# Rounding the experts' inner layer to half precision: every expert on DVE instead of every second one on ACT

## Chip, cores and metric

The kernel runs on the 8 NeuronCores of one Trainium2 chip. Every core runs the same program on its own columns of the data, and no core waits for another. The metric is the time on the device in microseconds of the slowest core. The engines of a core run side by side and meet only at semaphores: PE multiplies matrices, DVE and ACT work element by element, POOL does small side work, SP issues transfers.

## Reference

Patches of an image are embedded, text is appended, two LSTM layers run over the sequence with a residual, and a mixture of experts with a residual ends the network. The change touches the experts alone. For every token `x`, with 4 groups of 8 experts (128 inputs, 512 inner, 128 outputs):

```
z = _layernorm(x, ln_g, ln_b)
for g in range(G):
    iw = _topk_gate(z @ wg_inner[g], EK, E)
    moe = jnp.zeros_like(z)
    for e in range(E):
        h = jax.nn.relu(z @ W1[g, e] + b1[g, e])
        moe = moe + iw[:, e:e + 1] * (h @ W2[g, e] + b2[g, e])
    y = _layernorm(z + moe, gln_g[g], gln_b[g])
    out = out + gw[:, g:g + 1] * y
```

## The kernel before

The program has three parts: `make_tokens` (embedding), `lstms`, and from about 1318 us on `mixture`. A core's tokens are cut into 8 tiles of 116 (`NTILE`, `TT`), and each tile goes through all 32 experts (`NEXP`), so `mixture` has 256 expert steps, called n = 0 to 31 within a tile. A float32 matrix product is made of three float16 products: every operand is split into a high part (rounded to float16) and a low part (what the rounding left).

One expert takes these steps, each named by its function and line:

- `up` (PE, L1113): 12 matmuls of `z` by the first weights into the PSUM bank `pH[n % 4]`.
- `hidden` (ACT, L1185): four activations add the bias, apply relu and write `hid[n % 4]` in float32, 128 x 464.
- the high part `hidp[.., 0, ..]`, a copy of `hid` with rounding to float16. For odd n ACT does it directly behind its four activations (L1190). For even n DVE does it in `high` (L1358).
- `low` (DVE, L1364): `hid` minus the high part, to float16.
- `down` (PE, L1125): 12 matmuls of `hidp` by the second weights into `pO[n % 2]`.
- `mix` (DVE, L1374): adds `pO` times the gate's weight to `moe`.

The order on each engine is written out in Python loops and nothing reorders it. `AHEAD` is 3. At step n, PE issues `up(n+3)`, then `down(n)`; ACT issues `hidden(n+3)`; DVE issues `high(n+3)` if that expert is even, a piece of `head` (the norm and the gate of the next tile), `mix(n)`, `low(n+3)`, and a piece of `end` (the group's layer norm). `down(n)` waits for `low(n)` and for `mix(n-2)`, which frees its half of `pO`. `hid` and `hidp` have four buffers (`DEPTH`), so `hidden(n+3)` waits for `low(n-1)`. With every new group, at n = 0, 8, 16 and 24, PE also multiplies the second biases into `pB` (L1146), and DVE begins the group's sum with it (L1397).

In tile 0 there is more: the weights of all but the first six experts still come in through `stage` and are split there, 26 chunks with one ACT instruction (`split_high`, L1155) and one DVE instruction (`split_low`, L1225) each. They are issued at the start of a step, and `up` and `down` wait for them.

Of the kernel before, what the change touches and what calls it, by code (L numbers as in the profile page):

```python
# [848 lines left out]
def mixture(nc, own, ident, LAT, ln_g, ln_b, wg_group, wg_inner, W1, b1, W2, b2, gln_g, gln_b, out, NTILE, stage, ew1, ew2,  # L849
# [11 lines left out]
    NGATE = G + 1  # L861
    NEXP = G * E
    DEPTH = 4
    ON_ACT = (1, 3, 5, 7)
    NEND = 7
    NCH = 2 * NEXP // CH
    AHEAD = DEPTH - 1
# [4 lines left out]
    with ExitStack() as ctx:  # L872
# [123 lines left out]
        def there(m):  # L996
            return m + 1 + DEPTH
# [153 lines left out]
        def _(act):  # L1151
# [27 lines left out]
            def hidden(t, n):  # L1179
# [7 lines left out]
                ins.then_inc(hid_ready, 1)  # L1187
                if n % 8 in ON_ACT:
                    act.wait_ge(hid_ready, there(m))
# [19 lines left out]
        def _(dve):  # L1209
# [145 lines left out]
            def high(t, n):  # L1355
                if n % 8 not in ON_ACT:
                    dve.wait_ge(hid_ready, there(t * NEXP + n))
                    nc.vector.tensor_copy(hidp[:, n % DEPTH, 0, :, :], hid[:, n % DEPTH, :, :]).then_inc(hid_high[1], 1)  # L1358

            def low(t, n):  # L1360
                on_act = n % 8 in ON_ACT
                mine = [k for k in range(NEXP) if (k % 8 in ON_ACT) == on_act]
                dve.wait_ge(hid_high[0 if on_act else 1], t * len(mine) + mine.index(n) + 1)
                nc.vector.tensor_tensor(hidp[:, n % DEPTH, 1, :, :], hid[:, n % DEPTH, :, :], hidp[:, n % DEPTH, 0, :, :],  # L1364
                                        ALU.subtract).then_inc(hid_low, 1)
# [44 lines left out]
def fusion_kernel(nc, patT, direct, wtokT, first, gate_bias, W0, U0, b0, W1, U1, b1, ln_g, ln_b, wg_group, wg_inner,  # L1410
# [7 lines left out]
    with ExitStack() as ctx:  # L1418
# [17 lines left out]
        with ExitStack() as inner:  # L1436
            def sb(name, shape, dt=F32):
# [17 lines left out]
            lstms(nc, XN, hist0, hist1, w0, u0, w1, u1, bw, bias, RHS, CNT, masked, fst, L, LAT,  # L1455
                  (fW1, fW2, stage, ew1, ew2), b2s, small)
        mixture(nc, own, ident, LAT, ln_g, ln_b, wg_group, wg_inner, fW1, fb1, fW2, fb2, gln_g, gln_b, out, NTILE,
                stage, ew1, ew2, ht, b1r, b2s, wg, wi)

# [59 lines left out]
```

## Time and profile before

| | us |
|---|---|
| runs | 1725.28, 1743.7, 1819.2; median 1743.7 |
| profiled execution | 1724.51 |
| its span on the slowest core (the 8 cores: 1716.6 to 1722.7) | 1722.7 |
| `mixture` in it, first rounding (1323.6) to the end | 399.1 |
| busy in the span: PE, DVE, ACT | 1567.9, 1278.3, 1125.1 |

The profile shows one execution on the slowest core. An instruction's duration runs from its start to its end, and on ACT and DVE the next instruction often starts before that end; the busy time of a stretch counts overlapping time once. For PE the ends are modelled, so PE's busy time is not its peak rate. The idle time in brackets stands before an instruction, with what ended it.

### The profile page before, as it was taken

The page shows a single profiled execution, that of the slowest core. Times are in us where ns is not written, and L with a number is a line of the kernel's source. Part 1 is how long each engine was busy: PE and PEld are TensorE (multiplying, and loading weights), DVE is VectorE, ACT ScalarE, POOL GpSimd, SP SyncE. Part 2 cuts the span into 40 slices and gives each one's busy share as a digit, 9 for nine tenths or more (in the row PEclk, how much of TensorE's full clock was granted, in tenths as well). Part 3 has the DMA queues.
Part 4 walks back from the last instruction along what each step waited for, and adds up shares of the span by engine and source line. Part 5 has one row for each costly group of instructions (what it writes and reads, how often), then busy time and mean ns, then how long its engine had stood idle before and what let it go on. Part 6 is the DMA issues. An engine that isn't in the chain of part 4 may idle for free. (4 is left out here: it accounts for less than half of the span.)

```text
span 1722.7 us, 69178 instructions; the slowest of 8 cores (1716.6 to 1722.7 us)
## 1 busy us (share of the span) xinstructions
PE 1567.9 (91%) x28693; PEld 1468.6 (85%) x28693; DVE 1278.3 (74%) x5312; ACT 1125.1 (65%) x4310; POOL 132.2 (8%) x153
## 2 busy tenths in 40 slices
PE   7985888798999899999997999999993689999998
PEld 5655777687899799999997999999982689999998
DVE  4676666656666566678876887787875999999998
ACT  2332566556544344477775777777773989999997
POOL 2706100000000000000000000000000111111110
PEclk9997999999999999999999999999996899999999
DMA  7003000000000000000000000000001610000000
GB/s 178 2 10 105 27 3 3 2 3 3 2 3 3 2 3 3 3 3 3 3 3 3 3 3 4 3 3 3 3 3 44 197 55 6 5 4 6 6 4 5
DMA packets 28640, 31.26 MB, mean 18 GB/s; under 512 B 2071, under 2 KB 22885, under 8 KB 27904
## 3 DMA queue, kind: packets, MB, share of 16 engines
q1 hardware_dynamic: 28314, 26.70, 5.8%
q8 instruction: 230, 3.77, 0.9%
q14 instruction: 96, 0.79, 0.2%
HBM read 25.74 MB, written 0.96 MB: 15 GB/s over the span
## 5 line engine op out<-in xcount | busy, mean ns | idle before, releaser
L509 PE MATMUL zX<-hist,u 128*128 128x104 f16 x5040 | 354.9, 211 | 51.1 <-DVE hist L720 31.3
L509 PEld LDWEIGHTS zX<-hist,u 128*128 128x128 f16 x5040 | 263.2, 98 | 90.8 <-DVE hist L720 90.5
L509 PE MATMUL zY<-hist,u 128*128 128x104 f16 x5040 | 337.0, 210 | 0.0
L1185 ACT ACTIVATE hid<-pH,b1c 128x116 f32<-128x116 f32 x1024 | 274.7, 365 | 18.4 <-PE pH L1113 15.7
L509 PEld LDWEIGHTS zY<-hist,u 128*128 128x128 f16 x5040 | 266.6, 99 | 0.0
L509 PE MATMUL zX<-XN,w 128*128 128x104 f16 x3312 | 226.7, 212 | 0.0
L509 PE MATMUL zY<-XN,w 128*128 128x104 f16 x3312 | 224.6, 211 | 0.0
L696 DVE TENSOR_TENSOR fcX<-fioX,state 128x104 f32<-128x104 f32 x276 | 77.2, 280 | 184.2 <-ACT fioX L626 181.4
L626 ACT ACTIVATE fioX<-zX 128x208 f32<-128x208 f32 x167 | 57.5, 344 | 239.2 <-PE zX L509 239.2
L509 PEld LDWEIGHTS zX<-XN,w 128*128 128x128 f16 x3312 | 194.8, 100 | 0.0
L509 PEld LDWEIGHTS zY<-XN,w 128*128 128x128 f16 x3312 | 193.3, 99 | 0.0
L1113 PE MATMUL pH<-zTp,w1e 128*128 128x116 f16 x2496 | 165.6, 218 | 18.2 <-DVE w1e L1225 18.2
L1125 PE MATMUL pO<-w2e,hidp 128*116 128x128 f16 x2496 | 179.4, 222 | 2.1 <-DVE moe L1374 2.0
L1364 DVE TENSOR_TENSOR hidp<-hid,hidp 128x464 f16<-128x464 f32 x256 | 162.2, 634 | 8.8 <-ACT hidp L1190 7.8
L1125 PEld LDWEIGHTS pO<-w2e,hidp 128*116 128x116 f16 x2496 | 157.7, 134 | 7.9 <-DVE moe L1374 4.3
L616 ACT ACTIVATE fioZ<-zZ,bias 128x104 f32<-128x104 f32 x333 | 104.8, 349 | 85.1 <-PE zZ L509 85.1
L1113 PEld LDWEIGHTS pH<-zTp,w1e 128*128 128x128 f16 x2496 | 142.6, 100 | 19.5 <-ACT hid L1185 11.5
L509 PE MATMUL zX<-RHS,bw 128*128 128x104 f16 x668 | 131.0, 214 | 30.1 <-DVEq L815 20.0
L509 PE MATMUL zZ<-hist,w 128*128 128x104 f16 x2664 | 140.2, 209 | 1.1 <-DVE hist L729 1.1
L509 PE MATMUL zY<-RHS,bw 128*128 128x104 f16 x668 | 130.0, 213 | 0.0
L509 PEld LDWEIGHTS zZ<-hist,w 128*128 128x128 f16 x2664 | 127.8, 98 | 1.3 <-issue 1.3
L729 DVE TENSOR_TENSOR hist<-state,hist 128x104 f16<-128x104 f32 x469 | 123.1, 263 | 6.5
(197 smaller groups left out, 2927.6 us busy)
## 6 DMA issues: line engine op xcount, KB each, us to landing
stage<-in_L_ffn_W SPq DMA_DIRECT2D x32, 512.0 KB, 4.4
rows<-in_rows SPq DMA_DIRECT2D x1, 1404.0 KB
rows<-in_rows SPq DMA_DIRECT2D x1, 1248.0 KB
stage<-in_L_attn_W SPq DMA_DIRECT2D x2, 512.0 KB, 33.7
stage<-in_L_attn_U SPq DMA_DIRECT2D x1, 1024.0 KB, 34.3
rows<-in_rows SPq DMA_DIRECT2D x1, 832.0 KB
pat<-in_patches SPq DMA_DIRECT2D x1, 537.5 KB
ht<-own SPq DMA_DIRECT2D x8, 64.0 KB, 2.0
```

The costliest lines, as they stand in the source:

```text
L509: return pe.matmul(out, weights, moving, start=start, stop=stop, skip_group_check=True)
L616: return nc.scalar.activation(to, z(c, j)[:, g, :], func, scale=1 / WSCALE, bias=bias[:, 4 * c + g:4 * c + g + 1])
L626: nc.scalar.activation(fio[c][:, 0:2, :], z(c, j)[:, 0:2, :], ACT.Sigmoid, scale=1 / WSCALE)\
L696: nc.vector.tensor_tensor(fc[c][:, :], fio[c][:, 0, :], cells[c], ALU.mult)
L729: nc.vector.tensor_tensor(slot(c, 1, j), whole_h[c], slot(c, 0, j), ALU.subtract)\
L1113: mm = pe.matmul(pH[n % DEPTH][:, c * TT:(c + 1) * TT], expert(n)[0][:, wp, c * P:(c + 1) * P], zTp[:, u, zp, 0:TT], start=(wp + zp == 0), ...
L1125: mm = pe.matmul(pO[n % 2][0:TT, 0:P], hidp[:, n % DEPTH, hp, c, :], expert(n)[1][:, wp, c, :], start=(c + wp + hp == 0), stop=(c == HC - ...
L1185: ins = nc.scalar.activation(hid[:, n % DEPTH, c, :], pH[n % DEPTH][:, c * TT:(c + 1) * TT], ACT.Relu, bias=b1c[:, n, c:c + 1])
L1364: nc.vector.tensor_tensor(hidp[:, n % DEPTH, 1, :, :], hid[:, n % DEPTH, :, :], hidp[:, n % DEPTH, 0, :, :], ALU.subtract).then_inc(hid_lo ...
```

## The change

The set of experts (by n % 8) whose high part ACT makes becomes empty:

```diff
-    ON_ACT = (1, 3, 5, 7)
+    ON_ACT = ()
```

With it `hidden` on ACT ends behind its four activations for every expert, `high` on DVE issues its copy at every step, and `low` waits at every step for DVE's own semaphore `hid_high[1]`, never for ACT's. The values are the same. PE, POOL and SP have the same instructions in the same order.

On DVE in a steady tile (tile 1, steps n = 15 to 17), before; the rows are instruction numbers, line, operation, written and read tiles, shape:

```order
8603 L1358 CAST hidp<-hid 128x464
8604 L1274 TENSOR_TENSOR both<-xf,h 128x128
8605 L1374 SCALAR_TENSOR_TENSOR moe<-pO,wts,moe 116x128
8606 L1364 TENSOR_TENSOR hidp<-hid,hidp 128x464
8607 L1397 TENSOR_TENSOR moe<-z,pB 128x128
8608 L1374 SCALAR_TENSOR_TENSOR moe<-pO,wts,moe 116x128
8609 L1364 TENSOR_TENSOR hidp<-hid,hidp 128x464
8610 L1326 BN_STATS gstats<-moe 128x6
8611 L1358 CAST hidp<-hid 128x464
```

and with the change, at the same place:

```order
8629 L1358 CAST hidp<-hid 128x464
8630 L1274 TENSOR_TENSOR both<-xf,h 128x128
8631 L1374 SCALAR_TENSOR_TENSOR moe<-pO,wts,moe 116x128
8632 L1364 TENSOR_TENSOR hidp<-hid,hidp 128x464
8633 L1358 CAST hidp<-hid 128x464
8634 L1397 TENSOR_TENSOR moe<-z,pB 128x128
8635 L1374 SCALAR_TENSOR_TENSOR moe<-pO,wts,moe 116x128
8636 L1364 TENSOR_TENSOR hidp<-hid,hidp 128x464
8637 L1326 BN_STATS gstats<-moe 128x6
8638 L1358 CAST hidp<-hid 128x464
```

The rounding of the odd expert now stands at the head of step 16, in front of that step's `mix`; the `low` that needs it still stands behind the `mix`.

On ACT in tile 0, one piece of the difference:

```order
 L1185 ACTIVATE hid<-pH,b1c 128x116 x4
-L1190 CAST hidp<-hid 128x464
 L1155 ACTIVATE w2e<-stage 128x1024
 L1185 ACTIVATE hid<-pH,b1c 128x116 x4
 L1155 ACTIVATE w1e<-stage 128x1024
 L1185 ACTIVATE hid<-pH,b1c 128x116 x4
-L1190 CAST hidp<-hid 128x464
 L1155 ACTIVATE w2e<-stage 128x1024
```

The rounding is gone from behind the activations of odd experts, so the next step's activations, and here the next chunk's split, move up by its time.

## Rows read from the trace of the kernel before

**Rows 1.** Windows: stretch, length, busy time (instructions) per engine, PE's granted clock, DMA
```profile
core 3: us, PE busy (x) PEld busy (x) DVE busy (x) ACT busy (x) POOL busy (x), PEclk, DMA share, GB/s
1323.60:1399.40 75.80, 53.64 (x767) 50.68 (x765) 71.08 (x174) 68.29 (x177) 8.49 (x12) 0.89 0.54 155
...
1444.85:1490.30 45.45, 45.20 (x788) 43.51 (x786) 42.20 (x153) 43.21 (x151) 5.93 (x12) 1.00 0.02 6
...
1672.10:1714.60 42.50, 42.11 (x751) 40.97 (x748) 37.92 (x113) 41.21 (x141) 2.95 (x8) 1.00 0.02 5
...
1399.40:1672.10 272.70, 271.15 (x4713) 261.12 (x4711) 253.36 (x914) 259.51 (x907) 36.88 (x72) 1.00 0.02 5
```

**Rows 2.** Timeline of DVE: the last gate instruction of two tiles (start, duration, instruction)
```profile
1399.39 0.18 DVE L1314 TENSOR_SCALAR wts<-wt 128x40 f32<-128x40 f32 x1
...
1490.33 0.18 DVE L1314 TENSOR_SCALAR wts<-wt 128x40 f32<-128x40 f32 x1
```

**Rows 3.** Groups by line, 1399.4 to 1672.1: busy us, mean ns | idle before
```profile
L1364 DVE TENSOR_TENSOR hidp<-hid,hidp 128x464 f16<-128x464 f32 x192 | 121.6, 633 | 5.9 <-ACT hidp L1190 5.0
...
L1358 DVE CAST hidp<-hid 128x464 f16<-128x464 f32 x97 | 38.7, 399 | 12.8 <-ACT hid L1185 11.9
...
L1190 ACT CAST hidp<-hid 128x464 f16<-128x464 f32 x96 | 55.5, 578 | 3.0
```

**Rows 4.** Waits, 1399.4 to 1672.1: who for whom, us in total, times, longest
```profile
DVE hidp L1358 <- ACT hid L1185: 11.9, 31, 0.9
...
DVE hidp L1364 <- ACT hidp L1190: 5.0, 12, 0.6
PEld pO L1125 <- DVE moe L1374: 3.3, 11, 0.4
PE pO L1125 <- DVE moe L1374: 1.5, 6, 0.2
```

**Rows 5.** Timeline of PE in tile 1: two steps without a bias, and one with
```profile
1463.99 0.84 PE L1125 MATMUL pO<-w2e,hidp 128*116 128x128 f16 x12
1464.66 0.77 PE L1113 MATMUL pH<-zTp,w1e 128*128 128x116 f16 x12
1465.27 0.83 PE L1125 MATMUL pO<-w2e,hidp 128*116 128x128 f16 x12
...
1469.34 0.48 PE L1146 MATMUL pB<-b2s,wtT 32*128 32x128 f32 x2
1469.75 0.88 PE L1125 MATMUL pO<-w2e,hidp 128*116 128x128 f16 x12
```

**Rows 6.** Timeline around one rounding on DVE and one on ACT
```profile
1501.53 0.39 DVE L1358 CAST hidp<-hid 128x464 f16<-128x464 f32 x1
1501.84 0.34 DVE L1374 SCALAR_TENSOR_TENSOR moe<-pO,wts,moe 116x128 f32<-116x128 f32 x1
1502.10 0.63 DVE L1364 TENSOR_TENSOR hidp<-hid,hidp 128x464 f16<-128x464 f32 x1
1502.65 0.28 DVE L1340 TENSOR_TENSOR y<-gs,vec 128x128 f32<-128x128 f32 x1
...
1502.50 0.58 ACT L1190 CAST hidp<-hid 128x464 f16<-128x464 f32 x1
1502.98 2.09 ACT L1185 ACTIVATE hid<-pH,b1c 128x116 f32<-128x116 f32 x8
```

**Rows 7.** Timeline of DVE at steps 18 to 20 of tile 1, where it idles most
```profile
1473.70 0.32 DVE L1374 SCALAR_TENSOR_TENSOR moe<-pO,wts,moe 116x128 f32<-116x128 f32 x1
1474.59 0.64 DVE L1364 TENSOR_TENSOR hidp<-hid,hidp 128x464 f16<-128x464 f32 x1 [0.56 <-ACT hidp L1190]
1476.10 0.40 DVE L1358 CAST hidp<-hid 128x464 f16<-128x464 f32 x1 [0.86 <-ACT hid L1185]
```

**Rows 8.** Waits in tile 0, 1323.6 to 1399.4
```profile
PE pH L1113 <- DVE w1e L1225: 18.2, 11, 2.9
...
DVE hidp L1358 <- ACT hid L1185: 5.9, 9, 3.0
```

## Prediction, before the changed kernel was run

> **What bounds the kernel now.** I first read the profile's page for the split of the span, then the windows by tile, because the change acts only in the mixture and the shares of the whole span say nothing about it. Tile boundaries are the last gate instruction of a tile: the two in [rows 2] lie two tiles apart, so a tile takes (1490.33 - 1399.39) / 2 = 45.47 us. I cut the mixture into tile 0 (1323.6 to 1399.4), six steady tiles of 45.45 us (to 1672.1), tile 7 (to 1714.6) and a tail of 8.1 us without roundings.
>
> In a steady tile three engines are nearly full: PE is busy 45.20 of 45.45 us, ACT 43.21, DVE 42.20 [rows 1]. The reader should see how little room there is, and then ask which of the three really sets the pace. PE's 45.20 is not its floor: a step without extras, from one `down` to the next, takes 1465.27 - 1463.99 = 1.28 us, and a bias product adds 0.41 [rows 5], so 32 steps and four biases need 32 x 1.28 + 4 x 0.41 = 42.6 us, and the next tile's transposes and gates come on top. PE rarely waits visibly: 3.3 + 1.5 us in six tiles, for `mix` [rows 4]. PE sets the pace most of the time, with ACT and DVE close behind.
>
> DVE's idle time is what matters here. Over the six tiles it is 272.70 - 253.36 = 19.34 us [rows 1], 3.2 us a tile. Nearly all of it stands before two instructions: 12.8 us before the rounding of even experts, which waits for ACT's activations, and 5.9 us before `low`, which waits for the rounding of odd experts on ACT [rows 3]. It is not spread evenly. The largest pieces are 0.56 and 0.86 us in succession [rows 7], at steps where PE carries the next tile's transposes and ACT copies them; elsewhere DVE runs instruction behind instruction.
>
> Tile 0 is different. PE waits 18.2 us there for the split weights of DVE [rows 8], DVE is busy 71.08 of 75.80 us [rows 1], and DVE sets the pace.
>
> **The change, part by part.**
>
> *Off ACT:* 128 roundings, 16 a tile, 578 ns each [rows 3]. The next activation starts 1502.98 - 1502.50 = 0.48 us behind one [rows 6], so ACT loses 16 x 0.48 = 7.7 us a tile and falls from 43.2 to 35.5 us. The waits of `low` for ACT's rounding go with it. I book no direct gain for this; the relief appears below as idle time that DVE can fill.
>
> *Onto DVE:* the same 128 roundings. DVE's own ones last 399 ns [rows 3], but the next instruction starts 1501.84 - 1501.53 = 0.31 us behind one [rows 6]; starts are rounded to 0.01 us, so I take 0.315, a little on the safe side. That is 5.04 us a tile and 40.3 us in all. The operation is the same one on the same shapes, so I need no bound for its price.
>
> *The moved wait:* the odd rounding now waits for `hidden(n+3)` at the head of step n, with `mix(n)` queued behind it, and `down(n+2)` on PE waits for that `mix`. Before, `low` needed ACT's activations and 0.578 us of rounding. Now `low` stands 1502.10 - 1501.53 = 0.57 us behind the rounding's start [rows 6], with the `mix` in between. So `low` can start about as early as before when ACT is late; only `mix` moves back, by at most the rounding and its wait. The rounding's own end, 0.39 us after its start, comes before `low` is due, so the new wait of DVE on itself costs nothing here. In the prologue, where no `mix` lies between, it can cost 0.1 us once.
>
> *The sum.* In a steady tile DVE has 42.2 + 5.0 = 47.2 us of work in a tile of 45.45 us. It becomes the bound, and the only question is how much of its idle time the new work fills. If all is filled, the six tiles grow by 253.36 + 96 x 0.315 - 272.70 = 10.9 us; if none is, by 30.2. I choose 0.4 us of idle left per tile, since ACT is much lighter, the waits on its rounding are gone, and when DVE is the slow one, PE can work ahead until `mix` stops it two steps on. That gives 10.9 + 2.4 = 13.3 us. Some idle will stay at the places of [rows 7], because 1.4 us of idle falls on two steps there while the change adds only one rounding.
>
> Tile 0: 71.08 + 5.04 - 75.80 gives 0.3 us if the idle 4.7 is filled, 5.0 if not. The waits for ACT's activations in it are 5.9 - 3.0 = 2.9 us [rows 8] (the longest, 3.0, lies just ahead of the stretch, before its first rounding), and they come partly from the chain of split, `up` and `hidden`, which a lighter ACT shortens and doesn't remove; I take the middle, 2.7 us. Tile 7 to 1714.6: 37.92 + 5.04 - 42.50 gives 0.5 us, or 5.0. There is no next tile to prepare, so PE's steady 1.28 us a step rules more of it; I take 1.2. The tail has no rounding: 0.
>
> Together 13.3 + 2.7 + 1.2 = 17.2 us. Against the profiled execution's own 1724.51 us (span 1722.7) this makes 1741.7, so **1742 us**, 1.0% more. The median of the three runs, 1743.7, lies 1.1% above the profiled execution and the lowest, 1725.28, next to it, so my number is for a run like the lowest. All idle filled gives 10.9 + 0.3 + 0.5 = 11.7 us, 1736; none filled gives 40.3 us, 1765.
>
> **Rivals.**
>
> *DVE keeps its waits (slower by over 2%).* Every odd rounding could wait at the head of its step as even ones do now, 11.9 us in 31 waits [rows 4], and hold `mix` and with it PE and the next activations back, so that the three engines take turns. DVE has 19.3 + 4.7 + 4.6 = 28.6 us of idle in the three stretches. It loses 2% (34.5 us) if less than 40.3 - 34.5 = 5.8 us of this is filled; with none filled the time is 1765, and with the even experts' waits met a second time at odd ones (another 11.9 us) 1777. For it: the idle is at places that DVE's lighter steps cause, and is not all ACT's. Against it: ACT gets 7.7 us of air a tile, and between two `mix` that PE needs there are two whole steps.
>
> *Nothing slows, or the time falls.* The odd expert's rounding takes 0.40 instead of 0.578 us, ACT, which is the second fullest engine, is relieved by 18%, and DVE's waits for it (11.9 + 5.0 us in six tiles) vanish. If PE's pace then set the tile at about 42.6 us plus the next tile's work, seven tiles would gain at most 7 x 2.85 = 20 us: 1705. Against it stands DVE's work of 47.2 us: the rounding's start-to-start time would have to be under 3.25 / 16 = 0.20 us for the tile merely to hold at 45.45, and it is 0.31. I see nothing in the rows that makes DVE's other work shorter.
>
> The Trainium skill's Perfetto Trace Analysis, section Optimizing Scalar/DVE Operations, says that an operation which either engine can do is faster on DVE if one of its faster modes applies, but that moving some work to Scalar may make sense where DVE is saturated. By its first half alone this rival would come out; the trace agrees on the operation (399 against 578 ns) and, with DVE at 42.2 of 45.45 us, puts the case under the second half, which speaks against the change.
>
> *PE cools down.* If DVE's pace left gaps on PE long enough for the clock to fall from 1.00, as the mean of 0.89 in tile 0 where it waits 18.2 us [rows 1, 8], everything would slow. A DVE-bound tile gives PE 2 us of waits in 47.7, split over many steps, so I give it little; 10% of steady tiles at 0.89 costs about 3 us, inside the range.
>
> **Chances.** DVE becomes the bound and fills most of its idle: 0.77, between 1735 and 1755. DVE keeps its waits: 0.17, above 1755, nearly all of it above 1759, which is 2% over 1724.51. The time holds or falls: 0.06, between 1705 and 1735. A measurement of this kernel can tell about 2% from no change. Faster by over 2% needs 1690, which even the last rival doesn't reach: 0.02. Slower by over 2%: 0.16. Within 2%: 0.82. The range 1733 to 1764 leaves out about one part in ten below and above.
>
> **What would show it.** L1190 gone and 256 instead of 128 roundings at L1358, near 0.40 us each. A steady tile of 47.6 us with DVE busy 47.2 and ACT 35.5. DVE's waits for `hidden` down from 11.9 to about 2 us in six tiles, and PE's waits for `mix` up from 4.8 us to about 12. I'm wrong if the tile is 49 us or more with DVE's idle still near 3 us, or if DVE's busy time grows by something other than 5.0 us a tile.

## The result: 0.56% slower, and the profile after

The changed kernel takes 1736.26 us (median of 42 runs) against 1725.09 us for the kernel before (42 runs): a ratio of 1.0056, 95% interval 1.0045 to 1.0068. That is 8 to 12 us, clear of the measurement's uncertainty and about half of the 17 us that I forecast. The medians include disturbed runs, the ratio doesn't. The profiled execution took 1734.38 us, its span 1732.6, against 1724.51 and 1722.7.

The windows of the changed kernel, cut at the same instructions as [rows 1] to within 0.2 us, with the same columns:

```profile
1322.30:1398.70 76.40, 56.16 (x764) 52.41 (x763) 75.25 (x191) 59.52 (x160) 8.66 (x12) 0.85 0.55 154
...
1445.90:1493.10 47.20, 45.88 (x789) 43.74 (x788) 46.51 (x170) 36.04 (x135) 5.92 (x12) 1.00 0.02 5
...
1681.90:1724.40 42.50, 42.20 (x752) 41.07 (x750) 41.74 (x128) 34.20 (x125) 3.44 (x8) 1.00 0.02 4
...
1398.70:1681.90 283.20, 275.27 (x4714) 262.49 (x4713) 278.90 (x1008) 216.38 (x810) 35.50 (x72) 1.00 0.02 5
```

A steady tile grew from 45.45 to 47.20 us, six of them by 283.20 - 272.70 = 10.5 us. Tile 0 grew by 76.40 - 75.80 = 0.6 us, tile 7 by less than 0.1 (from its start to its last `low` 42.50 and 42.58 us), and the tail not at all. That makes 11.2 us in the mixture. (The gate instruction that opens the steady tiles starts at 1398.50, 0.2 us ahead of the cut; counted from it, the six tiles grew by 10.7 us and tile 0 by 0.5.) The first rounding, ahead of which nothing was changed, came 1.36 us earlier in this execution (1322.24 against 1323.60), which leaves the 9.9 us between the two profiled executions.

DVE is now busy 46.51 of 47.20 us and ACT only 36.04. The groups by line and the waits of the six steady tiles, beside [rows 3] and [rows 4]:

```profile
L1364 DVE TENSOR_TENSOR hidp<-hid,hidp 128x464 f16<-128x464 f32 x192 | 121.1, 631 | 0.0
L1358 DVE CAST hidp<-hid 128x464 f16<-128x464 f32 x192 | 75.5, 393 | 3.4 <-ACT hid L1185 3.2
```

```profile
PEld pO L1125 <- DVE moe L1374: 7.6, 18, 0.7
...
PE pO L1125 <- DVE moe L1374: 4.4, 12, 0.5
```

The idle time in front of `low` is gone (5.9 to 0.0 us) and that in front of the rounding fell from 12.8 to 3.4 us, with twice as many roundings. The waits went elsewhere: PE waits 7.6 + 4.4 = 12.0 us for `mix` instead of 4.8, and ACT waits 55.4 us for PE, where it waited 8.6. The chain that ended last says the same by engine; first the kernel before, then the changed one, from their pages. The shares are of the whole span and add up to about a quarter, since the chain reaches back only to the start of the mixture:

```profile
PE 17%; DVE 4%; ACT 1%; issue 1%; SPq 0%; DMA 0%; POOLq 0%; DVEq 0%; POOL 0%; ACTq 0%
```

```profile
DVE 14%; PE 6%; issue 3%; ACT 2%; SPq 0%; DMA 0%; DVEq 0%; POOLq 0%; ACTq 0%; POOL 0%
```

At steps 18 to 20 of tile 1, where DVE idled 0.56 and 0.86 us [rows 7], `low` no longer waits in the changed kernel, and the rounding behind it waits 0.29 us:

```profile
1476.55 0.63 DVE L1364 TENSOR_TENSOR hidp<-hid,hidp 128x464 f16<-128x464 f32 x1
1477.47 0.40 DVE L1358 CAST hidp<-hid 128x464 f16<-128x464 f32 x1 [0.29 <-ACT hid L1185]
```

### The profile page after: what moved, and what is told of

It reads as the page before. It is cut to its first block and busy times, and to the rows that moved or that the text cites. A ratio compares the mean times of both kernels' runs of the same rounds, so it can differ in the third digit from the quotient of the medians.

```text
span 1732.6 us, 69178 instructions; the slowest of 8 cores (1729.5 to 1732.6 us)
## 1 busy us (share of the span) xinstructions
PE 1573.5 (91%) x28693; PEld 1470.8 (85%) x28693; DVE 1309.7 (76%) x5440; ACT 1066.1 (62%) x4182; POOL 131.3 (8%) x153
## 5 line engine op out<-in xcount | busy, mean ns | idle before, releaser
L1185 ACT ACTIVATE hid<-pH,b1c 128x116 f32<-128x116 f32 x1024 | 282.2, 363 | 84.7 <-PE pH L1113 79.2
L1113 PE MATMUL pH<-zTp,w1e 128*128 128x116 f16 x2496 | 164.6, 217 | 17.1 <-DVE w1e L1225 17.1
```

Source lines behind the costliest of these rows:

```text
L1113: mm = pe.matmul(pH[n % DEPTH][:, c * TT:(c + 1) * TT], expert(n)[0][:, wp, c * P:(c + 1) * P], zTp[:, u, zp, 0:TT], start=(wp + zp == 0), ...
L1185: ins = nc.scalar.activation(hid[:, n % DEPTH, c, :], pH[n % DEPTH][:, c * TT:(c + 1) * TT], ACT.Relu, bias=b1c[:, n, c:c + 1])
```

## Experiments

The first theory (A) was that of the prediction: DVE had free time in every tile, and once it is used up DVE's own work bounds the tile. The rival (B) was that the engines take turns, and every rounding moved costs its share of 1.75 us whatever the rest does. Neither fitted all the runs, and a third (C) was tested.

### How many odd roundings stay on ACT

Four kernels: with 12, 8 and 4 of a tile's 16 odd roundings left on ACT, and with all 32 roundings there:

```diff
-    ON_ACT = (1, 3, 5, 7)
+    ON_ACT = (1, 3, 5)
```

```diff
-    ON_ACT = (1, 3, 5, 7)
+    ON_ACT = (1, 5)
```

```diff
-    ON_ACT = (1, 3, 5, 7)
+    ON_ACT = (5,)
```

```diff
-    ON_ACT = (1, 3, 5, 7)
+    ON_ACT = (0, 1, 2, 3, 4, 5, 6, 7)
```

> Three quarters of the odd experts (n % 8 = 1, 3, 5, 12 a tile) rounded on ACT, 20 of a tile on DVE. Theory A: DVE 42.9, ACT 41.3, both under PE: 44.8 to 45.3 us a tile, 1 to 4 us under the kernel before. Theory B: 45.9 us, 3 us over.

> Half of the odd experts (n % 8 = 1 and 5, 8 a tile) rounded on ACT, the other 24 of a tile on DVE. Theory A (free time: each engine's own work bounds a tile, and DVE had room for some roundings): DVE's work in a steady tile is 46.5 - 8 x 0.315 = 44.0 us, ACT's 43.2 - 3.8 = 39.4, so neither bounds; the tile is at PE's pace of 44.8 to 45.2 us, and the time 2 to 4 us under the kernel before. Theory B (turn-taking: every rounding that moves to DVE costs its share of the 1.75 us that a tile grew by): 46.3 us a tile, 5 us over the kernel before.

> A quarter of the odd experts (n % 8 = 5, 4 a tile) rounded on ACT, 28 of a tile on DVE. Theory A: DVE's work is 46.5 - 1.3 = 45.2 us and some 0.7 us stay idle, so a tile takes 45.7 to 46.2 us, 2 to 5 us over the kernel before in all. Theory B: 46.8 us a tile, 8 us over.

> All 32 roundings of a tile on ACT, none on DVE: the mirror of the change. Theory A: ACT's work is 43.2 + 16 x 0.48 = 50.9 us, so a steady tile takes 51 to 52 us with DVE busy 37 to 38, and the kernel is 35 to 45 us slower than before. Theory B: a rounding less on DVE gives back 0.11 us each, a tile of about 43.7 us, 11 us faster than before.

Measured against the kernel before: 1.0039 (1.0025 to 1.0053) with 12 on ACT, 1.0053 (1.0040 to 1.0066) with 8, 1.0075 (1.0061 to 1.0088) with 4, and 1.0319 (1.0301 to 1.0337) with all 32. The window of the six steady tiles of each, in that order:

```profile
1401.17:1680.44 279.27, 274.93 (x4714) 262.15 (x4712) 259.79 (x938) 252.14 (x882) 36.05 (x72) 1.00 0.02 5
```

```profile
1401.40:1682.66 281.26, 275.50 (x4717) 262.84 (x4715) 265.15 (x961) 238.76 (x858) 36.12 (x72) 1.00 0.02 5
```

```profile
1401.67:1687.09 285.42, 276.82 (x4714) 263.13 (x4712) 272.49 (x986) 228.80 (x834) 36.67 (x72) 1.00 0.02 5
```

```profile
1402.45:1719.33 316.88, 287.98 (x4727) 265.83 (x4725) 233.77 (x818) 310.79 (x1003) 26.60 (x72) 1.00 0.02 5
```

All on ACT makes ACT the bound (310.79 of 316.88 us busy), as A has it and against B, by more than A's 35 to 45 us: 55. But A fails on the mixtures. It put the first two below the kernel before and the third 2 to 5 us above it; they are 7, 9 and 13 us above. B has that sign and about half the size (3, 5 and 8 us). In the traces 4 on ACT makes a longer tile than none on ACT, which no theory had. The sums by tile show where A fails (a sixth of each window's length, of DVE's busy time, and the difference):

| odd experts (n % 8) moved to DVE | tile, us | DVE busy | DVE idle |
|---|---|---|---|
| none | 45.45 | 42.23 | 3.22 |
| 7 | 46.54 | 43.30 | 3.25 |
| 3, 7 | 46.88 | 44.19 | 2.69 |
| 1, 3, 7 | 47.57 | 45.42 | 2.16 |
| 1, 3, 5, 7 (the change) | 47.20 | 46.48 | 0.72 |

One execution of each was traced. Its eight cores agree on the tile to 0.1 us in each of these kernels (45.41 to 45.50 in the first row, 47.51 to 47.57 with 1, 3, 7 moved, 47.18 to 47.23 in the last), so the order of the rows is clear.

Four roundings of experts 7 mod 8 add 1.07 us of work and fill no idle time at all. The last four, experts 5 mod 8, add as much work and take away 1.44 us of idle. So it seems to matter less how much idle a tile has than where it lies.

### Where the idle time comes from

The timeline of the kernel with 12 on ACT, at steps 18 and 19, shows on DVE the same two waits as [rows 7], since expert 21 is 5 mod 8 and stayed on ACT:

```profile
1478.06 0.64 DVE L1364 TENSOR_TENSOR hidp<-hid,hidp 128x464 f16<-128x464 f32 x1 [0.56 <-ACT hidp L1190]
1479.57 0.40 DVE L1358 CAST hidp<-hid 128x464 f16<-128x464 f32 x1 [0.87 <-ACT hid L1185]
```

ACT's side of this place, in the kernel before:

```profile
1472.84 1.10 ACT L1185 ACTIVATE hid<-pH,b1c 128x116 f32<-128x116 f32 x4 [0.40 <-PE pH L1113]
1473.98 0.58 ACT L1190 CAST hidp<-hid 128x464 f16<-128x464 f32 x1
...
1474.93 2.12 ACT L1185 ACTIVATE hid<-pH,b1c 128x116 f32<-128x116 f32 x8
```

PE's two transposes for the next tile (L1089 and L1090, from 1471.75 to 1471.97, right ahead of expert 21's `up`) make expert 21's activations start late; then come its rounding and three copies (L1168 to L1170), and only then expert 22's activations, for which DVE waits at step 19. Theory C: DVE works back to back except at a few places where ACT is late; a rounding moved from right ahead of such a place gives idle time back, and any other costs its whole time. Its rival D: each costs its time wherever it lies. Three kernels tested it, with `n % 8 in ON_ACT` written as `n in ON_ACT` in the first two:

```diff
-    ON_ACT = (1, 3, 5, 7)
+    ON_ACT = tuple(k for k in range(1, 32, 2) if k != 21)
```

> The kernel before with the rounding of one expert of a tile, n = 21, moved from ACT to DVE. Theory C (place: DVE works back to back but for the places where ACT is late, and the largest, 0.49 and 0.87 us at steps 18 and 19, comes from ACT's rounding of expert 21 right ahead of its three copies for the next tile): DVE gets 0.27 us more work and loses about 1 us of idle, so a steady tile falls from 45.45 to 44.7 to 44.9 us and the time by 4 to 5 us. Theory D (number: every rounding moved costs 0.27 us of DVE's full time wherever it is): 45.7 us a tile, 1.9 us more.

```diff
-    ON_ACT = (1, 3, 5, 7)
+    ON_ACT = tuple(k for k in range(1, 32, 2) if k not in (1, 5, 13, 21))
```

> The kernel before with four roundings of a tile moved to DVE, those behind which it idled: experts 1, 5, 13 and 21. Theory C: DVE's work 42.2 + 1.1 = 43.3 us, idle from 3.3 to about 1.2 us, so 44.6 us a tile, which is also the pace of PE in the run without odd roundings; 5 to 6 us faster than before. Theory D: 46.5 us a tile, as in the run with three quarters on ACT, which moves as many, and 7 us slower.

```diff
-    ON_ACT = (1, 3, 5, 7)
+    ON_ACT = (1, 3, 7)
```

> The same number moved, but n % 8 = 5 (experts 5, 13, 21, 29) and not n % 8 = 7 as in the run with three quarters on ACT, which took 46.54 us a tile with 3.24 us of DVE idle. Theory C: 43.3 us of DVE's work and 1.5 to 1.8 us of idle, 44.8 to 45.1 us a tile, 2 to 4 us faster than before. Theory D: 46.5 us, 7 us slower.

The windows of the six steady tiles, in that order:

```profile
1401.59:1673.65 272.06, 271.14 (x4719) 261.08 (x4717) 256.43 (x919) 258.00 (x901) 37.77 (x72) 1.00 0.02 5
```

```profile
1400.20:1670.73 270.53, 269.72 (x4713) 260.64 (x4711) 260.94 (x938) 250.97 (x883) 37.13 (x72) 1.00 0.02 5
```

```profile
1398.33:1670.77 272.44, 270.94 (x4714) 261.21 (x4712) 261.34 (x937) 249.83 (x882) 34.20 (x72) 1.00 0.02 5
```

With expert 21 alone moved, the two waits of steps 18 and 19 (the first now in front of expert 21's own rounding) are 0.20 and 0.29 us, where they were 0.56 and 0.86:

```profile
1476.28 0.40 DVE L1358 CAST hidp<-hid 128x464 f16<-128x464 f32 x1 [0.20 <-ACT hid L1185]
...
1477.78 0.40 DVE L1358 CAST hidp<-hid 128x464 f16<-128x464 f32 x1 [0.29 <-ACT hid L1185]
```

Expert 21 alone: 45.34 us a tile. Experts 1, 5, 13 and 21: 45.09 us, DVE idle 1.60. Experts 5 mod 8: 45.41 us, where the same number at 7 mod 8 gave 46.54. So the place decides, as C has it and against D. C's sizes were too large: it had 44.7 to 44.9 us for expert 21 alone, 44.6 for the four and 44.8 to 45.1 for 5 mod 8. For expert 21 alone DVE's busy time grew by (256.43 - 253.36) / 6 = 0.51 us, not 0.27, and its idle fell by 0.6 us, not 1; with the four moved PE is busy 269.72 of 270.53 us. On the eight cores the tile is 45.24 to 45.34 us for expert 21 alone and 45.07 to 45.13 for the four, against 45.41 to 45.50 before; 5 mod 8, with 45.36 to 45.44, can't be told from it.

In the whole time the three stand at 0.9978 (0.9949 to 1.0006), 0.9989 (0.9951 to 1.0027) and 0.9979 (0.9952 to 1.0006). The last and the 7 mod 8 kernel (1.0025 to 1.0053) don't overlap, although they move the same number. That any of the three beats the kernel before in the whole time is not shown: at most 0.36 us less a tile is 2 to 3 us in all, and the intervals all reach 1.

### What bounds the two kernels

PE's work cut in both kernels by the same line, which leaves the product of the low weights out of `up`, 4 of its 12 matmuls:

```diff
-                    for wp, zp in TERMS:
+                    for wp, zp in ((0, 0), (0, 1)):
```

> The kernel before with one of the three terms of the first expert product left out (high weights and both parts of z stay; the low weights' term is dropped), 4 of 24 matmuls of a step: PE has 32 x 0.21 = 6.8 us less work in a tile. Theory A (PE set the pace before, ACT and DVE were close behind): the tile falls until ACT's 43.2 or DVE's 42.2 us bind, to 43.5 to 44.2 us. Theory B (turn-taking): by a part of PE's work in every step, 3 us or more, to 42.5 us or less.

> The changed kernel with the same term left out. Theory A (DVE's work bounds it now): the tile loses no more than the 0.7 us that DVE still idles, 46.4 to 47.2 us. Theory B: as much as in the kernel before, 3 us or more, to 44 us.

The windows of the kernel before, cut, and of the changed kernel, cut:

```profile
1397.34:1662.16 264.82, 246.75 (x3942) 225.69 (x3940) 251.66 (x913) 256.96 (x907) 39.62 (x72) 1.00 0.02 5
```

```profile
1399.18:1677.68 278.50, 253.48 (x3949) 226.93 (x3947) 276.46 (x1009) 214.92 (x810) 34.42 (x72) 1.00 0.02 5
```

With less work for PE (6.8 us a tile by the estimate above; its modelled busy time fell by 4.1), the kernel before falls by 1.3 us a tile (45.45 to 44.14), with ACT busy 256.96 of 264.82 us. In that window ACT's activations have the largest share of the chain that ended last, 32%, and DVE and PE take turns with them; before the cut PE's two expert products had 45 + 38 = 83%. The ratio to the kernel before is 0.9932 (0.9898 to 0.9967). The changed kernel falls by 0.8 us (47.20 to 46.42), to a DVE that is idle 0.34 us a tile; its ratio to the kernel before is 1.0036 (1.0010 to 1.0062), where it was 1.0056. So PE set the pace before with ACT and DVE close behind it, and DVE sets it now.

The other two start from the changed kernel. One puts one more rounding of every odd expert on DVE, into a tile `spare` that nobody reads (its allocation is not shown); the other leaves out the odd experts' rounding after tile 0, on both engines:

```diff
+                    if n % 2 == 1:
+                        nc.vector.tensor_copy(spare[:, :, :], hid[:, n % DEPTH, :, :])
                     nc.vector.tensor_copy(hidp[:, n % DEPTH, 0, :, :], hid[:, n % DEPTH, :, :]).then_inc(hid_high[1], 1)
```

> The changed kernel with one more rounding of every odd expert on DVE, into a spare tile that nobody reads, 16 more a tile. Theory A: DVE is full, so each costs its whole start-to-start time, 0.31 us: 47.20 + 5.0 = 51.9 to 52.3 us a tile, about 36 to 40 us over the changed kernel in all. Theory B: again 1.75 us a tile, 48.9 us, 12 us in all.

```diff
-                if n % 8 not in ON_ACT:
+                if n % 2 == 0 or t == 0:
                     dve.wait_ge(hid_ready, there(t * NEXP + n))
...
-                dve.wait_ge(hid_high[0 if on_act else 1], t * len(mine) + mine.index(n) + 1)
+                if n % 2 == 0 or t == 0:
+                    dve.wait_ge(hid_high[1], n + 1 if t == 0 else NEXP + (t - 1) * NEXP // 2 + n // 2 + 1)
+                else:
+                    dve.wait_ge(hid_ready, there(t * NEXP + n))
```

> The changed kernel with the high part of odd experts left as tile 0 wrote it in all later tiles: nobody rounds them, so ACT has the load of the changed kernel and DVE that of the kernel before. Theory A: PE alone sets the pace: 44.0 to 44.6 us a tile, under the 45.45 of the kernel before by what ACT's roundings cost it. If the relief of ACT brings nothing, 45.4 us.

```profile
1407.14:1715.52 308.38, 283.94 (x4714) 264.50 (x4712) 307.22 (x1105) 217.10 (x810) 34.43 (x72) 1.00 0.02 5
```

```profile
1405.43:1673.48 268.05, 267.97 (x4717) 260.25 (x4715) 250.93 (x914) 218.31 (x810) 42.63 (x72) 1.00 0.02 5
```

Once more as many roundings cost 51.40 - 47.20 = 4.2 us a tile (A had 4.7 to 5.1), 2.4 times what the change itself cost, and DVE has 0.19 us of idle left; the profiled execution took 1771.97 us. With a full DVE a rounding costs 4.2 / 16 = 0.26 us, a little under its 0.31 because 0.5 us more of idle was filled. B, with 1.75 us, is out. Without odd roundings the tile is 44.68 us (44.62 from the third of the six on), PE busy 267.97 of 268.05, and PE has all but a trace of the chain that ended last: this is PE's pace, and what ACT's roundings cost the kernel before is 0.8 us a tile. DVE still idles (268.05 - 250.93) / 6 = 2.9 us a tile there, so a lighter ACT alone doesn't remove DVE's idle. The ratio of this one, 0.9996 (0.9952 to 1.0040), resolves nothing.

## Why the prediction was right or wrong

**DVE becomes the bound: right.** DVE is busy 46.51 of 47.20 us, with a third of `up` left out on PE its tile falls by 0.8 us only, and one more rounding on DVE costs nearly its full time. Roundings last 393 ns (forecast 0.40), ACT is at 36.0 us (35.5), PE's waits for `mix` are 12.0 us (12), DVE's for `hidden` 3.2 us (2).

**The sum: wrong in size.** Of 17.2 us, 11.2 came in the mixture; the ratio says 8 to 12. Each of its three terms was too large: 10.5 for 13.3 us in the steady tiles, 0.6 for 2.7 in tile 0, under 0.1 for 1.2 in tile 7. The step that failed is "In a steady tile DVE has 42.2 + 5.0 = 47.2 us of work in a tile of 45.45 us". DVE's work came to 46.5 us: its busy time grew by (278.90 - 253.36) / 6 = 4.3 us, not 5.0, which is what the prediction itself named as a sign of being wrong.

The reason lies in how busy time counts. An instruction in front of a wait counts with its whole duration, one in front of a busy neighbour only up to that neighbour's start, 0.08 us less (0.63 against 0.55 for `low`, [rows 6]). So 42.2 us held time that DVE could give back once its idle was filled. The traces of the two kernels show it: there are 14.3 places a tile where DVE stands idle, however shortly, in the kernel before, and 7.0 in the changed one. With every instruction counted only up to the next one's start, the roundings take 5.05 us a tile before and 9.93 after, 0.31 each, and all others 37.18 and 36.58. That is 4.9 us more and 0.6 us less, and 0.6 us is 0.08 for each of the 7.3 places that went. Expert 21 alone goes the other way: one rounding, and 2.3 such places more, make 0.31 + 2.3 x 0.08 = 0.5 us, and 0.51 was measured.

The idle left was under-sized, 0.4 us a tile for 0.7, so the two errors of a steady tile partly cancel: 47.6 us was forecast and 47.20 came, partly by luck. My lower end, "all idle filled gives 11.7 us", was no bound, since it books as work what DVE could give back: the measured 11.2 lies below it. In tile 7, DVE's work with the change, 41.8 us up to the last `low`, stays under PE's 42.1 of before, so the tile keeps its length; I had made DVE's work 43.0 us there. In tile 0 I took the middle between idle filled and not filled; the idle fell from 4.7 to 1.2 us and DVE's busy time grew by about 4.0. The 0.6 us there is no clean size, as tile 0 takes 72.9 to 75.8 us on the eight cores before and 75.3 to 76.3 with the change.

**Which idle is filled: wrong in its reason.** I put the idle of [rows 7] down to PE's transposes and ACT's copies, and expected part of it to stay. The kernels with expert 21 or 5 mod 8 moved show that ACT's rounding right ahead was a large part of it. What I called idle time that DVE can fill with new work isn't filled by new work just anywhere: the four at 7 mod 8 fill none. The runs fit an account with two parts, ACT's rounding out of the way and PE ahead of DVE. For the first stands expert 21. For the second stand the 2.9 us of idle that stay when ACT is relieved and DVE gets no more work, and the fall from 3.2 to (264.82 - 251.66) / 6 = 2.2 us when PE alone is lightened. How much each part gives in the change was not separated. The kernel that leaves the 5 mod 8 on ACT keeps 2.16 us of idle, and so costs more than the change.

**The rivals.** DVE keeping its waits (1765) didn't come: its idle fell by 2.5 of 3.2 us a tile. That describes the kernels with 12 or 8 on ACT well, where 3.25 and 2.69 us stay. Nothing slows (1705 to 1735 in the chances) fell with DVE's work, as argued, although the profiled execution's 1734.38 lies inside it: by its mechanism the tile would have kept 45.45 us or less, and it took 47.20. On moving some work to Scalar where DVE is saturated, the Trainium skill (Perfetto Trace Analysis, Optimizing Scalar/DVE Operations) says that it may make sense. The trace agrees: the kernel that keeps 16 of 32 roundings on ACT is the faster one, with DVE at 42.2 of 45.45 us against 46.5 of 47.20. It depends on the place: at expert 21 the opposite move shortened the tile, 45.34 against 45.45 us. PE's clock stayed at 1.00 in the steady tiles; in tile 0, where PE waits 18.2 us for DVE's splits before and 17.1 after, its mean is 0.89 and 0.85.

**The range and the chances.** 1736.26 lies inside 1733 to 1764, near its low end, and the change is within 2%. It also lies 1.3 us inside the 1735 to 1755 of the favoured outcome, and the profiled execution, the kind of run that the sum was made for, lies 0.6 us outside: the bound was right, and that the number fell into that range was partly luck. And "about 2%" was far too coarse for what a measurement tells here: the interval is 0.23% wide. With the median of three runs shown, 1743.7, my 1742 reads as no change; measured against the profiled execution's 1724.51, on which the sum stands, it was an increase of 1.0%, and 0.56% was found.

## What to carry to other kernels

When an engine that is 93% busy gets more work, don't take its idle time as room: look at each piece of idle, who ends it, and whether the moved instruction stands right ahead of it. Four such instructions cost 1.1 us a tile at one place and nothing at another. And take work as start-to-start times, since a busy share also counts the ends of instructions behind which the engine stopped.

## What the runs showed beyond that

Leaving 4 roundings of 32 on ACT made a longer tile (47.57 us) than leaving none (47.20), though it took work off the engine that bounds. The whole times point the same way (1.0075 and 1.0056), but their intervals overlap. In the in-order streams of three engines so close to each other (45.2, 43.2 and 42.2 of 45.45 us), the work of the fullest engine is a worse guide than the waits at two or three steps of a tile.
